# A fused decoder layer on one core: the group stage set up inside the last batch of channel attention, ternary weights by way of HBM

## What was changed

- Stage A, last batch: the first weights of group 0 are loaded early (into the place of XQ of the last batch) and split while the `weighted` products run; the context product `kvx(0)`, the projections of the first tile and its turned queries are interleaved with the four blocks of attended rows, which now go to banks 4 to 7. The PSUM banks are assigned anew for that.
- The last batch's layernorms, turns, scaling and rounding stand in the first two pairs: statistics before T = 0, ScalarE applies them at T = 1, one block of 128 channels is turned, scaled and rounded at each of T = 2 to 5, and the residual is normed at T = 7.
- In the other batches the second layernorm's deviation is computed from the first's variance, without a second pass of statistics, and three of the four roundings stand between the row maxima of the next batch.
- The magnitudes are summed at T = 8 to 31. Then 24 pieces of 128 x 1024 are loaded, made ternary (two passes of ScalarE, a clip of VectorE), stored to HBM in bf16 at steps of groups 2 to 6, and fetched in three loads during the last pairs.
- The first rows of the feed-forward stage are prepared from T = 117 on, over the last three pairs.

```diff
-TURN = {(28, 2): 0, (28, 3): 1, (29, 1): 2, (29, 2): 3, (29, 3): 4, (30, 1): 5, (30, 2): 6, (30, 3): 7,
-        (31, 0): 8, (31, 1): 9, (31, 2): 10, (31, 3): 11}
+SUMS = {i + 8: i for i in range(NABS)}
+XTURN = {2: 0, 3: 1, 4: 2, 5: 3}
+TURN = {16 * g + 4 * b + st: i for i, (g, b, st) in enumerate(
+    [(g, b, st) for g in range(2, NG - 1) for b, st in ((1, 1), (2, 1), (2, 3), (3, 1), (3, 3))][:NABS])}
+XSTAT = {4 * NB * NG + o: t for t, o in enumerate((-11, -9, -6, -3))}
...
-        S0, S1, T0, T1, OB, P0, P1, MB = bank
+        OB, P0, P1, MB, S0, S1, T0, T1 = bank
...  TensorE, stage_a of the last batch
+                weighted(0)
+                weighted(1)
+                kvx(0)
+                weighted(2)
+                weighted(3)
+                for j in range(ST):
+                    if j >= 2:
+                        turn_q(0, j - 2)
+                    if j < 3:
+                        proj_kv(0, j)
+                    proj_q(0, j)
+                    attended(j)
+                turn_q(0, 2)
+                turn_kx(0)
+                turn_k(0)
...  TensorE, pair
+                    if T in XTURN:
+                        pe.wait_ge(s["pt_out"], 2 * T)
+                        turn_xn(NB - 1, XTURN[T], T1)
...
+                        elif h == 1 and T in XTURN:
+                            pe.wait_ge(s["xA_out"], 4 * (KT * (NB - 1) + XTURN[T] + 1))
...  ScalarE, pair
+                    if T in XTURN:
+                        x_out(NB - 1, XTURN[T], T1)
+                    if T == 1:
+                        norm_last()
...
+                    if T in SUMS:
+                        sum_abs(SUMS[T])
+                    if T in TURN:
+                        tern_scale(TURN[T])
+                        tern_round(TURN[T])
+                    if T == 7:
+                        residual_last()
...
+            def tern_scale(i):
+                act_f(wa[:], wa[:], ACT.Copy, scale=winv[:, w:w + 1], bias=INT_ROUND).then_inc(s["tern_scaled"], 1)
+            def tern_round(i):
+                act_f(wt[:], wa[:], ACT.Copy, bias=-INT_ROUND).then_inc(s["tern_int"], 1)
...  VectorE, pair
+                    if T in XTURN:
+                        dve.wait_ge(s["cq_ready"], T)
+                        quant_x(NB - 1, XTURN[T])
+                        dve.wait_ge(s["xq_ready"], KT * (NB - 1) + XTURN[T] + 1)
...
-                    if (n, st) in TURN:
-                        c = TURN[n, st]
-                        if c:
-                            tern_clip(c - 1)
-                        tern_scale(c)
-                    if n == TT - 1 and st:
-                        x_prepare(st - 1, (st - 1) % 2)
-                    if n == TT - 1:
-                        x_stats(st)
+                    if T - 1 in TURN:
+                        tern_clip(TURN[T - 1])
+                    if T in (4 * TT - 9, 4 * TT - 7, 4 * TT - 2):
+                        x_prepare((4 * TT - 9, 4 * TT - 7, 4 * TT - 2).index(T), 1)
+                    if T in XSTAT:
+                        x_stats(XSTAT[T])
```

More of the change, by code:

```diff
@@ L116, in build @@
         mv = sb(ctx, "mv", [P, ST, 2])
+        mxA = sb(ctx, "mxA", [P, KT])
+        suA = sb(ctx, "suA", [P, KT])
+        riA = sb(ctx, "riA", [P, KT])
+        rstd2 = sb(ctx, "rstd2", [P, ST])
+        rstdA = sb(ctx, "rstdA", [P, ST])
+        nmA = sb(ctx, "nmA", [P, ST])
+        nbA = sb(ctx, "nbA", [P, 2, ST])
         bnA = sb(ctx, "bnA", [P, ST, 6])
@@ L127, in build @@
         stA = ExitStack()
-        Wq, Wk, Wv, Wo = (sb(stA, f"W{c}", [P, KT, D]) for c in "qkvo")
+        Wk = sb(stA, "Wk", [P, KT, D])
+        Wq = sb(stA, "Wq", [P, KT, D])
+        tA = sb(stA, "tA", [P, KT, D])
         xT = sb(stA, "xT", [P, 2, KT, S])
+        Wv = sb(stA, "Wv", [P, KT, D])
+        Wo = sb(stA, "Wo", [P, KT, D])
+        pA = sb(stA, "pA", [P, KT, D])
         gm = sb(stA, "gm", [P, KT, D])
-        tA = sb(stA, "tA", [P, KT, D])
         vT = sb(stA, "vT", [P, KT, S])
-        pA = sb(stA, "pA", [P, KT, D])
@@ L176, in build @@
         y = sb(stC, "y", [P, 2, D])
+        yo = sb(stC, "yo", [P, 2, D])
+        hb = sb(stC, "hb", [P, F], BF16)
+        hT = sb(stC, "hT", [P, FT, P], BF16)
         xi = sb(stC, "xi", [P, D])
@@ L222, in build @@
         TT = NB * NG
[L224 to L232, removed]
+        wt = wa[:, 0:WABS // 2].bitcast(BF16)
         def split_weights(g, c, k):
@@ L265, in _, with load_proj @@
             load_xT(1, 1)
+            def load_proj(part):
+                if part >= 5:
+                    sp.wait_ge(s["wl_ready"], 2 * (part - 1))
+                lo = WCOL[WPART[part % 3][0]]
+                sp.dma_start(slot(part), ktile(a["wcat"][part // 3])[:, :, lo:lo + 256]).then_inc(part_loaded(part)[0], 16)
+            for part in range(3):
+                load_proj(part)
             for b in range(2, NB):
@@ L319, in _, with piece, load_tern @@
-            load_proj(0)
-            load_proj(1)
+            gu_cols = ktile(a["wgu"])
+            dn_cols = ktile(a["wdn"])
+            def piece(gu, dn, i):
+                if i < NABS1:
+                    return gu[:, i // 4, (i % 4) * WABS:(i % 4 + 1) * WABS]
+                return dn[:, 2 * (i - NABS1):2 * (i - NABS1) + 2, :]
+            def load_tern(i):
+                if i:
+                    sp.wait_ge(s["tern_stored"], 16 * i)
+                else:
+                    sp.wait_ge(s["abs_made"], NABS)
+                dst = wa[:] if i < NABS1 else wa[:].rearrange("p (k n) -> p k n", k=2)
+                sp.dma_start(dst, piece(gu_cols, dn_cols, i)).then_inc(s["tern_read"], 16)
@@ new lines, in store_tern, with fetch_tern @@
+            def store_tern(i):
+                sp.wait_ge(s["tern_made"], i + 1)
+                src = wt[:] if i < NABS1 else wt[:].rearrange("p (k n) -> p k n", k=2)
+                sp.dma_start(piece(scr_gu, scr_dn, i), src).then_inc(s["tern_stored"], 16)
+            def fetch_tern(i):
+                if i == 0:
+                    sp.wait_ge(s["tern_stored"], 16 * NABS)
+                sp.wait_ge(s["proj_q_made"], 4 * (TT - 3 + i))
+                sp.wait_ge(s["proj_kv_made"], 3 * (TT - 3 + i))
+                if i < 2:
+                    sp.dma_start(wgu[:, 2 * i:2 * i + 2, :], scr_gu[:, 2 * i:2 * i + 2, :]).then_inc(tern_loaded[i], 16)
+                else:
+                    sp.dma_start(wdn[:], scr_dn).then_inc(tern_loaded[i], 16)
@@ L332, in _ @@
                     copy_vx((n + 1) // 2)
+                if b == 1 and g + 1 < NG:
+                    load_context(g + 1)
+                if TT - 4 <= n < TT - 1:
+                    fetch_tern(n - (TT - 4))
+                for T in range(4 * n, 4 * n + 4):
+                    if T in SUMS:
+                        if SUMS[T] + 1 < NABS:
+                            load_abs(SUMS[T] + 1)
+                        else:
+                            load_tern(0)
+                    if T in TURN:
+                        store_tern(TURN[T])
+                        if TURN[T] + 1 < NABS:
+                            load_tern(TURN[T] + 1)
                 if b == 0 and g + 1 < NG:
                     load_out(g + 1)
[L335 to L344, removed]
                 if b < 3 and 3 * (g + 1) + b + 2 < 3 * NG:
@@ L370, in product, with turn_xn @@
                 return ins
[L372 to L379, removed]
+            def turn_xn(b, k, dst):
+                if k == 0:
+                    pe.wait_ge(s["xn_ready"], ST * b + ST)
+                for t in range(ST):
+                    ins = nc.tensor.transpose(dst[:, t * P:(t + 1) * P], xn[:, t, k * P:(k + 1) * P], identf[:])
+                ins.then_inc(s["xA_turned"], 1)
             def turn_g(b, j):
@@ L384, in turn_g, with stage_a @@
                 ins.then_inc(s["gA_made"], 1)
-            def stage_a(b, slot, first):
+            def stage_a(b, slot, first, last):
                 def value(f, dst):
@@ L422, in stage_a @@
                     pe.wait_ge(s["vA_out"], KT * b + 2)
-                    turn_xn(b - 1)
+                    for k in range(KT):
+                        turn_xn(b - 1, k, bank[4 + k])
                 if first:
@@ L439, in stage_a, with weighted @@
                     pe.wait_ge(s["w_loadedo"], 16)
-                for f in range(KT):
+                def weighted(f):
                     if f >= 2:
@@ L542, in project_out @@
                 ins.then_inc(s["out_made"], 1)
[L545 to L560, removed]
-            pe.wait_ge(s["qt_out"], 3)
-            turn_k(0)
-            turn_kx(0)
+            pe.wait_ge(s["ident_set"], 2)
+            for b in range(NB):
+                stage_a(b, b % 2, b == 0, b == NB - 1)
             def pair(g, b, first, last):
@@ L674, in gate_up @@
                 for half in range(2):
-                    dst = bank[(2 * j + half) % 4]
+                    dst = GU[(2 * j + half) % 4]
                     if j >= 2 or not first:
@@ L689, in turn_h @@
```

(149 more changed lines are left out.)

328 lines of the change are left out of this document (126 added, 202 removed).

## What the kernel has to compute

```python
# 1. channel attention: the score matrix is channels x channels
q, k, v = x @ Wq, x @ Wk, x @ Wv
w = softmax(q.T @ k / 4)                       # 512 x 512
x = layernorm(x + (w @ v.T).T @ Wo)

# 2. group stage: 8 groups of 2 heads, self and cross attention, fp8 rounding of the inputs
h = layernorm(x) * ln_w + ln_b
q, k, v, qx = (fp8(h / in_scale_c) * in_scale_c @ w_c * s_c for c in (q, k, v, qx))
q, k, qx, kx = (layernorm(t) per head of 128)  # kx, vx from ctx (64 rows)
cat = [softmax(q k / sqrt(128)) v, softmax(qx kx / sqrt(128)) vx]
x = layernorm(x + fp8(cat / smooth) @ wproj * s)

# 3. feed-forward with ternary weights: w -> clip(round(w / mean|w|), -1, 1) * mean|w|
h = silu(a) * b,  a, b = split(int8(x) @ tern(w_gate_up))
x = layernorm(x + int8(h) @ tern(w_down))
```

## Where the time went without the edit

| | before |
|---|---|
| time, median of 3 runs | 1865.3 us |
| profiled execution, its own time | 1863.95 us |
| span of its trace | 1861.9 us |
| TensorE busy | 1761.9 us (95%) |
| VectorE busy | 1442.0 us (77%) |
| ScalarE busy | 1096.4 us (59%) |
| GpSimd busy | 269.2 us (14%) |

### One profiled run, no edit

One profiled execution on the slowest core, in us unless ns is written; L12 is line 12 of the kernel. 1 busy time (PEld: TensorE's weight loads), 2 busy tenths in 40 slices (PEclk: granted clock), 3 DMA queues, 4 the chain that ended last, 5 costly groups with the idle time before them and its releaser, 6 DMA issues.

```text
span 1861.9 us, 31969 instructions
## 1 busy us (share of the span) xinstructions
PE 1761.9 (95%) x10933; PEld 1249.6 (67%) x11048; DVE 1442.0 (77%) x4621; ACT 1096.4 (59%) x2526; POOL 269.2 (14%) x417
## 2 busy tenths in 40 slices
PE   9999999369999999999999999999999999879998
PEld 4444454248777787778877787778877777644554
DVE  1235525578888888888888888888879888879997
ACT  1141422436766667766676666776666676667776
POOL 0000000111211212112111111111111121101111
PEclk9999999689999999999999999999999999989999
DMA  6000000211102001110110100111010102210000
GB/s 226 23 6 17 1 0 2 79 57 37 35 25 59 24 26 46 36 37 13 59 35 25 54 29 25 47 37 36 2 48 1 48 24 90 71 46 13 28 25 29
DMA packets 40495, 70.77 MB, mean 38 GB/s; under 512 B 2960, under 2 KB 21904, under 8 KB 39312
## 3 DMA queue, kind: packets, MB, share of 16 engines
q1 hardware_dynamic: 40336, 68.73, 11.4%
HBM read 63.47 MB, written 4.19 MB: 36 GB/s over the span
## 4 chain that ended last, share of the span: by engine, by line
PE 71%; DVE 15%; issue 9%; ACT 3%; POOL 2%; DMA 0%; POOLq 0%; DVEq 0%; ACTq 0%
PE bank L467 15%; PE bank L521 10%; PE bank L577 8%; PE bank L616 5%; PE bank L541 4%; PE bank L652 3%; PE bank L369 3%; PE bank L454 3%; PE bank L430 3%; PE bank L448 3%; PE bank L419 3%; PE bank L527 3%; PE bank L500 2%; PE bank L398 2%; PE bank L494 1%
## 5 line engine op out<-in xcount | busy, mean ns | idle before, releaser
L890 ACT ACTIVATE pr<-bank,nmx 128x512 f32<-128x512 f32 x256 | 175.0, 692 | 141.8 <-DVE nmx L1235 141.5
L467 PE MATMUL bank<-wqs,XQ 128*128 128x256 f16 x2048 | 248.6, 275 | 4.4 <-DVE x L1159 4.4
L521 PE MATMUL bank<-prT,KV 128*128 128x256 f32 x1024 | 244.6, 382 | 0.1
L577 PE MATMUL bank<-kT,qT 128*128 128x512 f32 x512 | 243.0, 597 | 0.7 <-ACT kT L823 0.7
L467 PEld LDWEIGHTS bank<-wqs,XQ 128*128 128x128 bf16 x2048 | 199.1, 99 | 45.0 <-issue 15.5
L521 PEld LDWEIGHTS bank<-prT,KV 128*128 128x128 f32 x1024 | 191.2, 192 | 52.1 <-issue 22.8
L1380 POOL TENSOR_TENSOR rdev<-gvar,cst 128x7 f32<-128x7 f32 x128 | 193.2, 1510 | 10.0
L878 ACT ACTIVATE yb<-bank,rsT 128x128 bf16<-128x128 f32 x512 | 146.7, 373 | 62.3 <-PE bank L527 62.3
L1378 POOL TENSOR_TENSOR gvar<-mvB,geps 128x7 f32<-128x7 f32 x128 | 29.0, 227 | 1041.5 <-DVE mvB L1119 1034.6
L1235 DVE TENSOR_REDUCE nmx<-bank 128x1 f32<-128x512 f32 x256 | 166.6, 680 | 10.5 <-PE bank L577 7.4
L616 PE MATMUL bank<-identf,pr 128*128 128x128 f32 x1024 | 152.1, 277 | 15.4 <-DVE pr L1139 14.8
(11 more groups left out here) (164 smaller groups left out, 3197.4 us busy)
## 6 DMA issues: line engine op xcount, KB each, us to landing
wst<-in_wcat SPq DMA_DIRECT2D x24, 512.0 KB, 3.9
wpst<-in_wproj SPq DMA_DIRECT2D x8, 1024.0 KB, 5.3
wa<-in_wgu SPq DMA_DIRECT2D x16, 512.0 KB, 3.5
xT<-in_xT SPq DMA_DIRECT2D x4, 1024.0 KB, 7.0
wkx<-in_wkvx SPq DMA_DIRECT2D x8, 512.0 KB, 4.8
wa<-in_wdn SPq DMA_DIRECT2D x8, 512.0 KB, 3.6
wst<-in_wgu SPq DMA_DIRECT2D x4, 1024.0 KB, 5.1
wqs<-in_wgu SPq DMA_DIRECT2D x4, 1024.0 KB, 5.0
```

The costliest lines, as they stand in the source:

```text
L467: ins = mm(dst, XQ[:, b, c, k, j * P:(j + 1) * P], w, start=(k == 0 and m == 0), stop=(k == KT - 1 and m == 1))
L521: mm(OB[:, 0:2 * P], KV[:, n % 2, t, P:2 * P], prT[:, st % 2, t, :, :].rearrange("p h s -> p (h s)"), start=(t == 0), stop=(t == ST - 1))
L577: mm(SB_[h][:], qT[:, h, st * P:(st + 1) * P], kT[:, :], start=True, stop=True).then_inc(s["scores_made"], 1)
L890: act_f(pr[:, h, :], SB_[h][:], ACT.Exp, bias=nmx[:, st, h:h + 1], accum_out=su[:, st, h:h + 1]).then_inc(s["exp_done"], 1)
```

## Timing with the edit

The kernel now needs 2.2% less time.

The kernel after takes 1823.8 us (median of four runs, 1820.19 to 1825.75) against 1864.57 us for the kernel before in the same comparison: a ratio of 0.9778, with a 95% interval of 0.9761 to 0.9796. It is 2.2% faster. The profiled execution has a span of 1822.9 us, 39.0 us less than before.

The account below looks back on a forecast made before the run. TensorE was taken to bound both long stages, so only the gaps could be won. The terms summed as 1865 - 47 + 12 - 15 + 5 = 1820 us, with 1802 to 1839 us in 8 cases of 10.

Parts of the forecast that it names:

- the passage: Between stage A's last product and the first scores: projections between attended blocks, norm and rounding moved away, about 47 us saved.
- the first pairs: First pairs after the first scores: roundings exceed VectorE's free time by some 2 us in four steps, plus extras; 12 us lost.
- The end: Last four pairs, where VectorE is full: scaling and clip go and the rows' preparation is spread; 15 us saved.
- the steady pairs: Steady pairs: ScalarE's added ternary passes, near 46 us in all, mostly hide; 5 us charged.
- 23 us for the projections and waits: Left in the stretch before the first scores: projections worth 18 us at full speed plus some 5 us of waits.
- The other side: Ternary passes delay exponentials in full (46 us), first-pair roundings and scaling stall TensorE (25 us): 1874 us; slower given 0.04.

## Review

### Why the prediction was right

The forecast was 1820 us in 1802 to 1839, and 1823.8 us were measured. That it came so close is partly luck. At the passage 54.8 us were won where 47 were forecast, and in the first pairs 30.1 us were lost where 12 were forecast, so the two together gave 24.7 us and not 35. The end gave 3.2 us more than its term, and the steady pairs took 1.1 us less. Besides, half of what the passage won was work that was only moved into the first pairs, at no profit.

**Main cause of the gain.** Two stretches were chains over several engines while TensorE stood idle. The passage from channel attention to the group stage nets 24.7 us (the lead at T = 12), and the last pairs and the passage to the feed-forward stage 18.2 us; 3.9 us go back in the steady pairs. In the passage the two parts that count were each undone: with the attended blocks made first and the projections behind them the kernel took 1833.2 us, 9.4 us more, and with the splitting of the weights put behind stage A as well 1843.4 us, another 10.2 us. At the end, with the preparation of the first feed-forward rows put back into the last pair, the 15 steps up to T = 127 still took 145.5 us (145.7 in the kernel after, 162.4 before). So by elimination what wins there is that the ternary pieces left those steps; no run put the pieces back.

**The passage (47 us forecast).** The first scores came at 339.7 us instead of 394.5, 54.8 us earlier. I had left 23 us for the projections and waits; only 15.7 us were left behind the old end of stage A, because most projections run between the attended blocks. Of the two causes that I named, the projections between the attended blocks and the norm and rounding moved out, only the first lasted. With the norm and rounding put back before the first step, that step starts 27.5 us later and the kernel took 1823.4 us, no more than with them in the pairs. What lasts is the interleaving, the early split, which I had not named, and about 6 us that were not isolated; the trace of before has in that stretch a second pass of layernorm statistics and a wait of 3.6 us for a load, and neither is on the chain after.

**The first pairs (12 us forecast, the term that failed).** I reasoned that VectorE is busy for 8 of 10 us of a step, that a rounding of 3.94 us fills the free 2 us, and that only the other 2 are lost. 30.1 us were lost, 26.3 of them in the four steps with a rounding. With the four roundings cut out, these steps took 46.4 us instead of 66.0. About 1.4 us of that difference are a higher TensorE clock in that run; the rest is 4.5 to 4.7 us for each rounding of 4.7 us, its whole length. The failed step is to weigh the work against the engine's free time. VectorE had some: without the roundings it was idle for 10.8 of 46.5 us. But that time lies at its waits, such as 2.42 us ahead of the attention output at T = 4, where it waits for ScalarE; the rounding stands behind that output in VectorE's program, between it and the accumulation that the next step needs. Free time in another place of an in-order program did not take it up. And the wait ahead of the output is itself made by the change, which puts ScalarE's scaling there: in the kernel before VectorE was busy for 34.8 of 39.6 us in the same steps, so that not 2 but 1.2 us a step were free. The length was short too: I had left out the first of the five passes, so a rounding is 4.7 us, not 3.94. The Trainium skill, "VectorE: DVE Perf Modes", section "The perf-mode tier table (the rule you actually need)", gives 1224 ns for `tensor_tensor` on 2048 bf16 elements and 693 ns for `tensor_scalar`; the trace agrees, with 1.23 and 0.69 us. The other 6.7 us of loss in these steps belong to the scaling and turn (2.7 us a step on ScalarE, some of it hidden), 2.9 us came before T = 2, and 0.9 between T = 6 and T = 12. Of the 2.9 us, 2.3 are the clock: the step T = 0 took 15.0 us at 0.84 and, in the run without the roundings, 12.7 us at 1.00.

**The steady pairs (5 us forecast).** 3.9 us were lost between T = 12 and T = 108. ScalarE does 1.20 + 1.06 us per piece, 24 times, 54 us in all (I had 46). This is not all added: the sums of the magnitudes, 1.33 us each, moved from most of these steps to T = 8 to 31. Between T = 36 and T = 96 ScalarE's busy time rose from 394.3 to 418.4 us, by 24.1, and the lead shrinks by 5.3 us, from 20.3 to 15.0; between T = 12 and T = 32, where the sums went, it rose by 14.5 us, and the lead shrinks by 0.2. So most of it hides. The passes stand at the end of a step, where ScalarE waits for maxima anyway: its idle time ahead of the exponentials between T = 36 and T = 96 fell from 67.3 to 49.2 us. Whether the 5.3 us are the passes or the clips of 0.40 us on VectorE was not tested. The mean of the weights is about neutral: the step that waits for it moved from T = 96 to 100, where the lead grows by 5.1 us, to T = 32 to 36, where it shrinks by 4.3.

**The end (15 us forecast).** 15.8 us were won from T = 108 to T = 127 and 2.4 us behind that. I reasoned that VectorE is full there, so that what leaves it is won. In the 15 steps from T = 112 eleven scalings of 1.28 us and ten clips of 0.68 us are gone, 20.9 us of VectorE's time, and 16.7 us were won: most of it, though not all. That the preparation is spread won nothing in these steps; it costs about 3.4 us wherever it stands in them.

**The other side** (the passes of ScalarE and the roundings all on the path, 1874 us) was half true. The roundings were in full on the path, and the 25 us that it gave to the first pairs are near the 26.3 us that the four steps lost. The passes of ScalarE mostly were not on it.

### What to carry to other kernels

Before work is moved beside a busy stage to fill an engine's free time, look where in the step that time lies: an engine that runs its program in order spends it only at the place of the wait, and a piece that stands between two waits of the loop costs its whole length, here 4.5 to 4.7 us for a rounding of 4.7 us on an engine that without it is idle for a fifth of these steps. Moving a chain out of a passage pays only if it finds such a place; what paid here was to start work earlier that had no need to wait (the split of the weights, 10.2 us), to alternate two kinds of TensorE work of which one waits for other engines (9.4 us), and to take side work out of steps in which VectorE is full (16.7 us, by elimination). The Trainium skill says in "Perfetto Trace Analysis", section "Optimization Strategy", that where the most-contended engine changes over time, interleaving the regimes may help; the traces agree for the projections among the attended blocks and not for the roundings among the pairs.

### What the runs showed of the hardware

The granted clock of TensorE differs between runs at the same place of the same program. Between 340 and 356 us, just after a wait of about 1 us ahead of the first scores, it was 0.80 in the kernel after and 1.00 in the kernel without the roundings, whose programs do not differ until later; the start of T = 2 differed by 3.9 us. The first four score products took 3.62 us in the one and 1.95 us in the other. In the kernel without the roundings the mean clock of the whole execution was 1.000; in the kernel after it fell to its lower level six times between 339.7 and 435.2 us, and in one step of these pairs (T = 3) that cost at least 1.4 us. In the passage before, TensorE was busy for 26.3 of 70.5 us and its mean clock was 0.67, between the two levels of 1.2 and 2.4 GHz. A difference of a few us between kernels with idle stretches has to be read step by step, not from one time.

A sum over partitions on GpSimd seems to hold up what stands behind it in that engine's program. In the kernel after the chain has a wait of 5.3 us at 712.8 us, where the head deviations of the next tile stand behind the sum of the weights' magnitudes. The trace gives the sum 0.41 us at 710.77 us and then nothing on GpSimd until 718.08 us:

```profile
712.31 0.46 DVE mvB L1176 x5
712.76 5.32 issue
718.36 1.55 POOL rdev L1497
```

Both kernels pay it, at different steps: in the kernel before the same wait is 5.45 us, at 1360.6 us. No run took the sum out, so the cause is read from the order of the program.
